# Units of maxima spread by work, maxima split with queries as rows, and VectorE's copies, scalings, normalisations and rests on ScalarE and GpSimd

## What was changed

The slots of stacks go from 3 to 4. In place of two units a step, place_units goes from the last step back to the first and puts into each step up to three units, as long as their VectorE cost fits in the step's TensorE cost by constants of the file; a chunk's last unit stays 12,000 (in the same nanoseconds) ahead of the chunk. The maxima are split on GpSimd as 128 rows of 16, turned by one matmul with a bf16 identity and copied by ScalarE. The turned outputs are copied by ScalarE and scaled by GpSimd, VectorE keeping the reciprocal. GpSimd also takes the normalisations of the prepared quarters and the rests of their projections, whose result ScalarE copies first. Some later steps of a quarter move by one.

```diff
-SLOTS = 3
-AHEAD = 5
+SLOTS = 4
...
-UPS = 2
-assert len(UNITS) == UPS * NS
 FIRST = [min(i for i, step in enumerate(STEPS) if step[0] == n) for n in range(NG)] + [NS]
+CHUNK_START = {(n, c): min(i for i, step in enumerate(STEPS) if step[:2] == (n, c)) for n in range(NG) for c in range(NCH)}
 CHUNK_END = {(n, c): max(i for i, step in enumerate(STEPS) if step[:2] == (n, c)) for n in range(NG) for c in range(NCH)}
-LEAD = KB + AHEAD
-def unit_at(s, k):
-    u = UPS * (s + LEAD) + k
-    return u if u < len(UNITS) else None
+COPY_OUTPUTS = {e + 1: key for key, e in CHUNK_END.items()}
+TURN_OUTPUTS = {e + 2: key for key, e in CHUNK_END.items()}
+assert len(TURN_OUTPUTS) == len(CHUNK_END)
+PREPARE = [FIRST[GROUPS * (b + 1)] + 3 for b in range(B)]
+def quarter_steps(offset):
+    return {PREPARE[b] + 4 * g + offset: (b, g) for b in range(B) for g in range(NCH)}
+TURN_ATTN, PRODUCT, OUTER = (quarter_steps(n) for n in (0, 2, 4))
+TURN_HAT, PROJECT_Q, PROJECT_K, PROJECT_V = (quarter_steps(n) for n in (7, 9, 10, 12))
+PART2_Q, PART2_K = (quarter_steps(n) for n in (10, 11))
+STORE = {PREPARE[b] + 17: b for b in range(B)}
+END = NS + 2
+PE_STEP, PE_STEP_COLUMN, PE_UNIT, PE_UNIT_COLUMN = 300, 3.25, 15, 0.4
+DVE_UNIT, DVE_MASK, DVE_CHUNK, DVE_JOIN = 100, 100, 250, 200
+DVE_QUARTER = ((PRODUCT, 1950), (OUTER, 1250))
+WAY_OF_STACK = 8
+WAY_OF_MAXIMA = 12000
+MOST_UNITS = 3
+SHARE = (1.25, 1.06)
+SAVED = 1500
 LAST_UNIT = {(n, c): max(i for i, unit in enumerate(UNITS) if unit[0] == n and unit[2] // QPC == c)
              for n in range(NG) for c in range(NCH)}
-JOIN_AT = {(u // UPS - LEAD, u % UPS): key for key, u in LAST_UNIT.items()}
-TURN_MAXIMA = {u // UPS - LEAD + 1: key for key, u in LAST_UNIT.items()}
-COPY_OUTPUTS = {e + 1: key for key, e in CHUNK_END.items()}
-TURN_OUTPUTS = {e + 2: key for key, e in CHUNK_END.items()}
-assert len(TURN_MAXIMA) == len(LAST_UNIT) and len(TURN_OUTPUTS) == len(CHUNK_END)
-PREPARE = [FIRST[GROUPS * (b + 1)] + 3 for b in range(B)]
-def quarter_steps(offset):
-    return {PREPARE[b] + 4 * g + offset: (b, g) for b in range(B) for g in range(NCH)}
-TURN_ATTN, PRODUCT, OUTER, INNER = (quarter_steps(n) for n in (0, 2, 3, 4))
-TURN_HAT, PROJECT_Q, PROJECT_K, PROJECT_V = (quarter_steps(n) for n in (6, 8, 9, 11))
-REST_Q, REST_K, PART3_Q, PART3_K = (quarter_steps(n) for n in (9, 10, 10, 11))
-STORE = {PREPARE[b] + 16: b for b in range(B)}
-LOAD = {FIRST[n - 2] + 1: n for n in range(SLOTS, NG)}
-END = NS + 2
+def place_units():
+    steps, lasts, left, s, saved = {}, [], len(UNITS) - 1, NS - 1, 0
+    while left >= 0:
+        dve = DVE_CHUNK * (s in TURN_OUTPUTS) + sum(cost for at, cost in DVE_QUARTER if s in at)
+        share = SHARE[group_of(STEPS[max(s, 0)][0])[0]]
+        pe = share * (PE_STEP + PE_STEP_COLUMN * STEPS[s][4]) + saved if s >= 0 else 0
+        taken = []
+        while left >= 0 and len(taken) < MOST_UNITS:
+            n, pair, qb, ck, w, diag = UNITS[left]
+            start = CHUNK_START[n, qb // QPC]
+            if start <= s or sum(length for at, length in lasts if at < start) < WAY_OF_MAXIMA:
+                break
+            cost = 2 * (w + DVE_UNIT + DVE_MASK * diag) + DVE_JOIN * (left in LAST_UNIT.values())
+            more = share * (PE_UNIT + PE_UNIT_COLUMN * w)
+            of_group = left - min(i for i, unit in enumerate(UNITS) if unit[0] == n) + 1
+            urgent = n >= SLOTS and of_group > MOST_UNITS * (s - FIRST[n - SLOTS + 1] - WAY_OF_STACK)
+            if s >= 0 and dve + cost > pe + more and not urgent:
+                break
+            dve, pe = dve + cost, pe + more
+            taken.append(left)
+            left -= 1
+        steps[s] = taken[::-1]
+        lasts.append((s, max(dve, pe - saved, PE_STEP)))
+        saved = min(pe - dve, SAVED)
+        s -= 1
+    return steps
+UNITS_OF = place_units()
+LEAD = -min(UNITS_OF)
+STEP_OF = {u: s for s, units in UNITS_OF.items() for u in units}
+JOIN_AFTER = {u: key for key, u in LAST_UNIT.items()}
+TURN_MAXIMA = {STEP_OF[u] + 1: key for key, u in LAST_UNIT.items()}
+STORED_AT = {LAYERS * GROUPS + GROUPS * b: s for s, b in STORE.items()}
+LOAD = {}
+for n in range(SLOTS, NG):
+    free = max(FIRST[n - SLOTS + 1], STORED_AT.get(n, 0) + 2, *LOAD, 0)
+    LOAD[min(s for s in TURN_MAXIMA if s > free)] = n
...
         def split(n, c):
-            pool.wait_ge(*taken(("maxima", n, c)))
             count = 4 * (NCH * n + c)
-            src = mrows[:, n % SLOTS, c, :]
-            to = mparts[:, n % SLOTS, c, :, :]
+            src = negmax[:, n % SLOTS, c, :]
+            to = msplit[:, n % SLOTS, c, :, :]
+            pool.wait_ge(negmax_ready, NCH * n + c + 1)
             nc.gpsimd.tensor_tensor(to[:, 0, :], src, zeros[:], ALU.add).then_inc(m_split, 1)
...
-            nc.gpsimd.tensor_tensor(to[:, 2, :], mrest[:, 1, :], zeros[:], ALU.add).then_inc(mparts_ready, 1)
+            nc.gpsimd.tensor_tensor(to[:, 2, :], mrest[:, 1, :], zeros[:], ALU.add).then_inc(msplit_ready, 1)
...
-        def scale(n, b, g):
+        def normalise(n, x, to, b, g):
...
+            pool.wait_ge(rstd_done[n], i + 1)
+            for k in range(4 * i, 4 * i + 4):
+                nc.gpsimd.tensor_scalar(to[:, k, :], x[:, k % x.shape[1], :], mean_var[n][:, k, 0:1],
+                                        rstd[n][:, k, 1:2], ALU.subtract, ALU.mult).then_inc(normed[n], 1)
+        def take_rest(which, b, g):
+            n = 2 * (NCH * b + g) + which
+            pool.wait_ge(part1, n + 1)
+            nc.gpsimd.tensor_tensor(rest[:, which, :], whole[:, which, :], parts[:, which, 0, CH * g:CH * g + CH],
+                                    ALU.subtract).then_inc(rest1, 1)
...
+        def scale_outputs(n, qc):
+            layer, b, g = group_of(n)
+            pool.wait_ge(sums_ready, NCH * n + qc + 1)
+            nc.gpsimd.tensor_tensor(
+                m["attn"][:, b, 4 * qc:4 * qc + 4, GW * g:GW * g + GW].rearrange("p k (j d) -> p k j d", j=HG),
+                outputs[:, qc, :, :, 0:DH], sums[:, qc].to_broadcast([P, CH // P, HG, DH]), ALU.mult
+            ).then_inc(scaled, 1)
...
-            if s in TURN_MAXIMA:
-                split(*TURN_MAXIMA[s])
             if 0 <= s < NS and diagonal[s]:
                 mask(s)
+            if s + 1 in TURN_MAXIMA:
+                split(*TURN_MAXIMA[s + 1])
+            if s in TURN_OUTPUTS:
+                scale_outputs(*TURN_OUTPUTS[s])
             if s in PRODUCT:
-                scale("outer", *PRODUCT[s])
+                normalise("outer", total, m["x1"], *PRODUCT[s])
             if s in OUTER:
-                scale("inner", *OUTER[s])
-            if s in PART3_Q:
-                third(0, *PART3_Q[s])
-            if s in PART3_K:
-                third(1, *PART3_K[s])
+                normalise("inner", m["x1"], hat, *OUTER[s])
+            if s in PART2_Q:
+                third(0, *PART2_Q[s])
+            if s in PART2_K:
+                third(1, *PART2_K[s])
+            if s in PROJECT_Q:
+                take_rest(0, *PROJECT_Q[s])
+            if s in PROJECT_K:
+                take_rest(1, *PROJECT_K[s])
...
         def turn_maxima(n, c):
             to = bank_of(("maxima", n, c))
-            pe.wait_ge(negmax_ready, NCH * n + c + 1)
+            pe.wait_ge(msplit_ready, NCH * n + c + 1)
             claim(("maxima", n, c))
-            nc.tensor.transpose(ring[to][0:HG * QPC, 0:P], negmax[:, n % SLOTS, c, :], ident[:]
-                                ).then_inc(bank_made[to], 1)
+            nc.tensor.matmul(ring[to][0:PARTS * HG * QPC, 0:P],
+                             msplit[:, n % SLOTS, c, :, :].rearrange("p s i -> p (s i)"), identb[:],
+                             start=True, stop=True).then_inc(bank_made[to], 1)
...
-            if unit_at(s, 0) is not None:
-                unit(unit_at(s, 0))
+            units = iter(UNITS_OF.get(s, []))
+            for u in itertools.islice(units, 1):
+                unit(u)
             if 0 <= s < NS:
                 if s == FIRST[STEPS[s][0]] or s - 1 in CHUNK_END.values():
                     n, qc = STEPS[s][:2]
-                    pe.wait_ge(mrows_in[qc], M_IN * (n + 1))
+                    pe.wait_ge(mrows_in[n % SLOTS][qc], M_IN * (n // SLOTS + 1))
                 scores(s, 0)
                 scores(s, 1)
-            if unit_at(s, 1) is not None:
-                unit(unit_at(s, 1))
+            for u in itertools.islice(units, 1):
+                unit(u)
             if 1 <= s <= NS:
                 values(s - 1)
+            for u in units:
+                unit(u)
...
-            nc.scalar.activation(parts[:, which, 0, CH * g:CH * g + CH], ring[bank_of(key)], ACT.Copy
+            nc.scalar.activation(whole[:, which, :], ring[bank_of(key)], ACT.Copy).then_inc(bank_read[bank_of(key)], 1)
+            act.wait_ge(*taken(key))
+            nc.scalar.activation(parts[:, which, 0, CH * g:CH * g + CH], whole[:, which, :], ACT.Copy
                                  ).then_inc(part1, 1)
...
```

(134 more changed lines are left out.)

30 lines of the change are left out of this document (15 added, 15 removed).

## The program it belongs to

```python
x = query                                        # (2, 1024, 128), 16 heads of 8
scores = q @ k.T / sqrt(8); scores = where(causal, -1e9, scores)
x = layernorm(x + softmax(scores) @ v @ wo)      # L0_attn
h = layernorm(x) * ln1_w + ln1_b
h = x + softmax(q2 @ k2.T / sqrt(8)) @ v2 @ w_proj   # no mask
h = h + moe(layernorm(h) * ln2_w + ln2_b)        # argmax over 8 experts, gelu, hidden 512
x = layernorm(x + h)
```

## Where the time went without the edit

| | before |
|---|---|
| median of 3 runs | 872.75 us (872.65 to 873.61) |
| profiled execution | 873.44 us, span 871.4 us |
| granted TensorE clock, mean | 0.914 |
| TensorE matmuls busy | 696.5 us (80%) |
| VectorE busy | 651.7 us (75%) |
| ScalarE busy | 472.1 us (54%) |
| GpSimd busy | 228.2 us (26%) |

### Profiler output for the unedited kernel

How to read it: one execution, slowest core, us unless ns; L and a number is a source line. 1 busy time by engine, 2 the same in 40 slices (tenths; PEclk the granted TensorE clock), 3 DMA queues, 4 the chain that set the end, 5 groups by cost and what they waited for, 6 DMA issues and landing times. The chain is left out here.

```text
span 871.4 us, 15330 instructions
## 1 busy us (share of the span) xinstructions
PE 696.5 (80%) x5342; PEld 260.9 (30%) x5343; DVE 651.7 (75%) x1620; ACT 472.1 (54%) x588; POOL 228.2 (26%) x443
## 2 busy tenths in 40 slices
PE   5714788688777878788889999999999999850995
PEld 2301222222222322222222222222222222350884
DVE  2948677686778677899978999999999993160464
ACT  1400465464544655466477777777777778610442
POOL 4210332422324332322211000000000000056486
PEclk9955799998988999999899999999999999955898
DMA  4242402102010401211012010101010000152231
GB/s 121 79 144 86 142 2 57 44 13 56 15 44 2 128 15 43 48 29 35 1 42 83 20 44 12 45 13 45 10 49 1 1 2 2 38 156 97 80 80 31
DMA packets 34215, 42.58 MB, mean 49 GB/s; under 512 B 8087, under 2 KB 23592, under 8 KB 34144
## 3 DMA queue, kind: packets, MB, share of 16 engines
q1 hardware_dynamic: 31936, 37.21, 15.2%
q0 software_dynamic: 1600, 3.36, 1.1%
q10 hardware_dynamic: 608, 1.07, 0.5%
HBM read 28.74 MB, written 12.93 MB: 48 GB/s over the span
## 5 line engine op out<-in xcount | busy, mean ns | idle before, releaser
L831 ACT ACTIVATE probs<-st 128x1024 f32<-128x1024 f32 x448 | 393.2, 930 | 230.0 <-PE st L695 227.5
L915 DVE TENSOR_REDUCE maxima<-mx 128x1 f32<-128x512 f32 x640 | 406.5, 685 | 48.3 <-PE mx L681 46.0
L681 PE MATMUL mx<-km,qm 64*128 64x512 bf16 (+3 forms) x896 | 172.9, 377 | 88.6 <-DVE maxima L915 40.2
L712 PE MATMUL po<-probs,vt 128*9 128x512 f32 (+3 forms) x1792 | 221.8, 568 | 25.7 <-POOL probs L619 25.1
L695 PE MATMUL st<-qm,km 64*128 64x512 bf16 (+3 forms) x896 | 163.7, 365 | 0.4
L695 PE MATMUL st<-qe,ke 64*128 64x512 bf16 (+3 forms) x896 | 163.9, 365 | 0.0
L681 PEld LDWEIGHTS mx<-km,qm 64*128 64x128 bf16 x896 | 51.6, 94 | 308.1 <-issue 159.1
L911 DVE CUSTOM_DVE_ANT_0 masked_scores<-mask,mx 128x128 f32<-128x128 f32 (+3 forms) x256 | 114.1, 484 | 34.5 <-PE mx L681 33.2
L600 POOL TENSOR_TENSOR mparts<-mrows,zeros 16x128 bf16<-16x128 f32 x32 | 14.4, 451 | 340.9 <-DVE mrows L928 340.9
L619 POOL TENSOR_SCALAR_AFFINE_SELECT probs<-probs 128x256 f32<-128x256 f32 x128 | 50.5, 403 | 126.6 <-ACT probs L831 125.4
L695 PEld LDWEIGHTS st<-qe,ke 64*128 64x128 bf16 x896 | 46.3, 96 | 42.9 <-issue 4.1
(11 more groups left out here) (167 smaller groups left out, 541.6 us busy)
## 6 DMA issues: line engine op xcount, KB each, us to landing
qm<-parts_q SPq DMA_DIRECT2D x64, 96.0 KB
km<-parts_k SPq DMA_DIRECT2D x64, 96.0 KB
w<-in_L_ffn_w SPq DMA_DIRECT2D x8, 512.0 KB, 7.6
qe<-mparts SPq DMA_DIRECT2D x192, 2.0 KB
slots<-no_token SPq DMA_DIRECT2D x1, 2955.5 KB, 11.5
moe_taken<-slots SPq DMA_DIRECT2D x23, 128.5 KB, 2.2
qm<-parts_q SPq DMA_DIRECT2D x32, 64.0 KB
km<-parts_k SPq DMA_DIRECT2D x32, 64.0 KB
```

The lines of the kernel that those rows point to most:

```text
L681: nc.tensor.matmul(ring[to][:, 0:w], qm[rows, n % SLOTS, qb // QPC, pair, qb % QPC * P:qb % QPC * P + P], km[rows, n % SLOTS, pair, ck * C ...
L712: mm = nc.tensor.matmul(po[VW * j:VW * j + VD, q0:CH], vt[:, b, kb, H // 2 * half + PAIRS * g + pair, :], probs[:, (2 * s + pair) % PROBS, ...
L831: nc.scalar.activation(probs[:, (2 * s + pair) % PROBS, :, 0:w], st[pair][:, :, 0:w], ACT.Exp).then_inc(exp_done, 1)
L915: nc.vector.tensor_reduce(to, bank[:, 0:w], X, ALU.max).then_inc(bank_read[bank_of(key)], 1)
```

## Expected

The prediction took VectorE to set the pace in the second part, TensorE close behind, and no engine to be full in the causal part. Gains of 11, 20 and 5 us sum to 36: 837 us, from 812 to 866.

## Timing with the edit

Run time went down by 2.4%.

The kernel after takes 851.43 us (median of 4 runs, 850.51 to 854.09), the kernel before beside it 873.18 us (4 runs, 872.65 to 873.78): a ratio of 0.9756, with a 95% interval from 0.9732 to 0.9779. It is faster by 21.8 us, where 36 were forecast.

A forecast was written before the change was run, and what follows sets the result against it.

The forecast's parts named there:

- the way to a slower kernel: Attention: split behind GpSimd's masks delays TensorE's turn and ScalarE's copy; would end at 885 us; slower given chance 0.12.
- Spreading the units by work should win 20 us: Causal part: placing units by work wins back some 40% of TensorE's idle time, about 50 us in 240: 20 us.
- VectorE sets the pace in the second part, so 17 us off it give 11: Second part: half of about 35 us taken from VectorE lies here, 17 us; with TensorE following at 97%, 11 counted.
- The long wait that was read as VectorE's pace: Second part: TensorE's weight loads wait 52.3 us over 260 us for VectorE's maxima.
- Five us at the start: Start, where no step runs beside the first units and TensorE is busy 27.1 of 44 us: 5 us gained.
- That the stretch without units at the end stays: End: the unit-free stretch remains, since the last chunk's maxima are still needed 8 steps before the end.
- don't become the limit: Attention: GpSimd takes scalings and normalisations, ScalarE some 25 us more in all; neither becomes the limit.

## Looking back

### Why the prediction was right in its direction and wrong in its reasons

The forecast was 837 us, from 812 to 866, as a sum of three gains: 11 us of VectorE's time in the part without a mask, 20 us by spreading the units in the causal part, 5 us at the start. The kernel takes 851.43 us against 873.18.

**The main cause is the order on GpSimd, which the sum left out.** In the kernel before, the split of a chunk's maxima stood ahead of the step's masks in GpSimd's fixed order; it waited for TensorE's turn and VectorE's copy (2.78 us in the case read) and took 2.4 us, and TensorE's value products waited for the masks behind it, 25.1 us in 12 waits over the causal part. With nothing changed but these two in the old kernel, the masks first, it took 840.4 us, 32 us less, and the 96 causal steps 268.5 us in place of 299.7: TensorE was idle for 19.5 us less in them and, at a higher granted clock (0.97 in place of 0.92), busy for 11.7 us less. The change makes the same swap and more. Put back in the new kernel, the old order made it 863.5 us, 12 us more, of which 8.8 lie in the causal steps and 3.6 ahead of the first unit, where the order plays no part. The forecast named this very place, but as the way to a slower kernel: it said that the split now stands behind the masks and that TensorE's turn would wait for it. That wait did come, 7.2 us over 64 steps, and moving it away gained nothing.

**"Spreading the units by work should win 20 us" failed, in its sign.** With the units two in a step again and all else of the change kept, the kernel took 838.6 us, 12.8 us less than with the spreading; put onto the old kernel with a fourth slot and nothing moved, the spreading made it 886.7 us, 14 more. All of TensorE's idle time in the causal part was read as a mismatch of the two engines' work in a step. It was 62.2 us over the 96 steps, and 19.5 of them went with the masks first; the wait for masks, 25.1 us, stood on the page and was not followed to what stands ahead of the masks on GpSimd. Of what is left the spreading won nothing: TensorE was idle for 43.4 us of the causal steps with two units in each, and for 52.4 us with the spreading.

**"VectorE sets the pace in the second part, so 17 us off it give 11" failed for the plain steps.** Their 64 steps took 175.1 us with VectorE busy 168.2 us, and 174.8 us with it busy 164.8 us, in the new kernel with an even two units in a step; TensorE was busy 170 us in both. What was taken from VectorE bought nothing there: TensorE is as full. The long wait that was read as VectorE's pace was that of the weight loads, which overlap the matmuls; the unit matmuls themselves waited for VectorE's maxima for 3.6 us in 64 steps. The moved work did pay in the steps 96 to 144, where VectorE also does the work of the prepared quarters: 155.1 us with the masks first alone, 145.4 us with the work moved and a fourth slot as well. And the spreading then lost 6 to 7 us in the plain steps: with steps of three units and of one, and two units more over the 64 steps, each engine waits for the other in turn, and they take 181.7 us. With exactly two in each of these steps it was 174.8 us again; but the units were then placed otherwise in the steps ahead, which took 7.9 us more, and the kernel stayed at 850.9 us. In the causal steps the spreading lost 4.2 us (272.2 us in place of 268.0), and not by their number of units, 191 in place of 192. It lost 5.0 us in the first 48 of them, with 100 units in place of 96, and won 0.8 in the other 48, with 91. How much of that is steps of three units was not told apart.

**"Five us at the start" failed.** The forecast read it from TensorE's idle time between 66 and 110 us, but the steps begin at 89.1 us, so nearly half of that stretch already has steps beside the units. The first exponential came later, at 94.6 us. With two units in every step and all else of the change kept it came at 92.5 us, where the first scores waited 5.4 us for the first maxima to land: the stacks of a fourth slot were loaded ahead of them, and their send was issued at 83.7 us, against 74.1 in the old kernel with the masks first. The spreading put 32 units before the first step and not 26, which is the other 2.1 us.

**That the stretch without units at the end stays** held (33.7 us before, 33.8 after), as did that ScalarE (58% busy) and GpSimd (29%) don't become the limit.

In sum, as differences of the measured times and in this order: the swapped order 32 us, the moved work and the fourth slot about 2 more (838.6 and 840.4, with ratios whose intervals overlap), the spreading 13 back, and so about 21, for the 21.8 us measured. In another order the shares are others, as the swap taken out of the new kernel shows. That the time fell within the forecast's range is luck: a gain that the sum did not have stood in for gains that did not come.

### What to carry to other kernels

When an engine in fixed order waits long for something that isn't urgent, look at what stands behind it in that order: the cost is not in its own row but in the idle time of those who wait for the next item. Before balancing work by a budget, take the waits out; a placement that is even in time by a cost table can be worse than a plain even one where two engines that are both nearly full hand three banks to and fro. And a part that two engines filled to 96 and 97% was not shortened by relieving one of them. Last, a buffer slot more has a price at the start where its loads are issued ahead of something that the first step waits for.

### What the runs showed of the hardware

TensorE's granted clock fell within the loop of the kernel before, 13 times, one of them 1.2 us after a wait of 2.11 us for masks. Its mean over the first 48 steps was 0.92; with the masks first it was 0.97, and the same 5342 matmuls were busy 13.8 us less over the span. So the waits for masks cost more here than idle time: of the 31.2 us by which the causal steps got shorter without them, 19.5 were TensorE's idle time and 11.7 its busy time, for the same 2045 matmuls. The Trainium skill, "TensorE: Matmul & The Clock Gate", Part 1, says that the clock gate has two states and that the throttled one is the default, which activity releases; the traces here agree in that the clock is always at one of two levels, and that with TensorE's waits for masks taken out 9 of 13 falls in the loop went too.

GpSimd's cost of a two-input operation went by the elements of a partition, not by the partitions: 417 ns for 16x128 (451 where the output is bf16) and 407 ns for 128x128; 222 ns for 128x16 and 1162 ns for 128x512. From 16 to 512 elements that is some 1.9 ns an element above a start of about 0.2 us, and from 512 to 2048 (one operation, 4498 ns) 2.2 ns. An operation of the split took half the time as 128 rows of 16 that it had taken as 16 rows of 128. The Trainium skill, "GPSIMD Engine Reference", section 3.1, gives about 2.6 cycles an element for an operation with two inputs, and counts them at 1.2 GHz: 2.2 ns, an estimate by its figure. The rows here agree: 2.2 ns for the longest operation, 1.9 ns for the shorter ones.
